# Slot feed-forward: other weight layout, inputs split 128 + 64, outputs moved from SBUF to SBUF

**Profile.** The page is one execution under the profiler, slowest core; times in us unless marked ns, Lnnn a source line. Parts: engine busy times, 40 slices in busy tenths (PEclk is TensorE's granted clock), DMA queues, the critical chain, the costliest instruction groups (busy, mean ns, idle before and its releaser), DMA issues. The chain is left out here.

```text
span 2465.6 us, 35212 instructions
## 1 busy us (share of the span) xinstructions
PE 1952.5 (79%) x13660; PEld 1211.8 (49%) x13660; DVE 1533.3 (62%) x2742; ACT 848.9 (34%) x1336; POOL 580.6 (24%) x455
## 2 busy tenths in 40 slices
PE   5956867675665867667589999999999999994596
PEld 5722322222223534344366666666666667663485
DVE  3757989989965211111367787777777777774232
ACT  3014535343423100000145454555545454541010
POOL 0005454534521000000113132323222222323101
PEclk9977777887786978778789999999999999996698
DMA  6010000000008999951300011011101110101584
GB/s 181 1 33 0 0 0 1 0 0 0 1 0 225 259 249 252 240 109 41 79 2 25 16 40 40 11 31 40 40 2 40 40 40 1 40 2 40 166 254 133
DMA packets 55751, 164.74 MB, mean 67 GB/s; under 512 B 12150, under 2 KB 28842, under 8 KB 54858
## 3 DMA queue, kind: packets, MB, share of 16 engines
q1 hardware_dynamic: 46122, 123.26, 19.5%
q10 hardware_dynamic: 8704, 37.75, 5.9%
q0 software_dynamic: 768, 1.57, 0.2%
HBM read 153.32 MB, written 9.24 MB: 66 GB/s over the span
## 5 line engine op out<-in xcount | busy, mean ns | idle before, releaser
L1734 PE MATMUL enc_g<-s_enc_h1T,s_enc_w 96*128 96x512 f32 x576 | 262.5, 606 | 15.7 <-ACT s_enc_h1T L1564 15.7
L514 POOL TENSOR_TENSOR s_mam_dbu<-s_mam_dtu,s_mam_b 128x1536 f32<-128x1536 f32 x64 | 221.3, 3461 | 190.2 <-ACT s_mam_b L562 109.9
L815 DVE TENSOR_TENSOR_SCAN s_mam_state<-mam_da,s_mam_dbu 128x512 f32<-128x512 f32 x192 | 220.5, 1204 | 46.4 <-ACT mam_da L602 23.6
L1521 POOL TENSOR_TENSOR s_enc_var<-s_enc_var,s_enc_neg_half 128x2 f32<-128x2 f32 x96 | 67.1, 699 | 744.2 <-DVE s_enc_var L1858 744.2
L704 PE MATMUL mam_y<-s_mam_hc,s_kept_ident 128*128 128x512 f32 x384 | 222.2, 725 | 0.7 <-DVE s_mam_hc L821 0.7
L602 ACT ACTIVATE mam_da<-s_mam_dt,s_mam_decay 128x480 f32<-128x480 f32 x192 | 124.0, 660 | 251.1 <-DVE s_mam_state L815 244.4
L1744 PE MATMUL enc_g<-s_enc_w,s_enc_gT 128*128 128x192 f32 x1152 | 199.7, 330 | 1.0 <-ACT s_enc_gT L1602 0.9
L1810 DVE TENSOR_SCALAR s_enc_kbd<-s_enc_kT,s_kept_head_rows 96x512 f32<-96x512 f32 x192 | 187.0, 1041 | 15.7 <-ACT s_enc_kT L1572 15.7
L1744 PEld LDWEIGHTS enc_g<-s_enc_w,s_enc_gT 128*128 128x128 f32 x1152 | 185.9, 190 | 6.1 <-issue 2.1
L1670 PE MATMUL enc_g<-s_enc_hT,s_enc_w_qkv 96*96 96x512 f32 x384 | 173.6, 606 | 17.8 <-ACT s_enc_hT L1564 11.8
L1734 PEld LDWEIGHTS enc_g<-s_enc_h1T,s_enc_w 96*128 96x128 f32 x576 | 106.8, 192 | 146.7 <-issue 146.7
(11 more groups left out here) (324 smaller groups left out, 3643.9 us busy)
## 6 DMA issues: line engine op xcount, KB each, us to landing
s_ffn_w<-ffn_w SPq DMA_DIRECT2D x32, 1152.0 KB
s_ffn_w<-ffn_w ACTq DMA_DIRECT2D x32, 1152.0 KB, 23.1
s_enc_w<-enc_w SPq DMA_DIRECT2D x24, 576.0 KB, 8.6
s_moe_wi<-moe_wi SPq DMA_DIRECT2D x23, 576.0 KB, 5.9
s_moe_wo<-moe_wo SPq DMA_DIRECT2D x23, 576.0 KB, 5.3
s_tok_x<-x_grid SPq DMA_DIRECT2D x6, 1296.0 KB, 12.1
s_enc_rows<-enc_rows SPq DMA_DIRECT2D x12, 576.0 KB, 6.6
s_enc_w_qkv<-enc_w_qkv SPq DMA_DIRECT2D x12, 432.0 KB, 3.8
```

The costliest lines, as they stand in the source:

```text
L514: nc.gpsimd.tensor_tensor(dbu[s % 2][:, :, :], dtu[n % 2][:, :, :], b_sb[s % 2][:, :].unsqueeze(1).broadcast_to([P, CI, HTOK]), ALU.mult). ...
L815: nc.vector.tensor_tensor_scan(state[s % 2][:, c, :], da_bank[q % 2][:, :], dbu[s % 2][:, c, :], 0.0, ALU.mult, ALU.add).then_inc(scanned, 1)
L1521: nc.gpsimd.tensor_tensor(v, v, half[:, 0:1].broadcast_to([P, 2]), ALU.pow).then_inc(rstd1_ready if first else rstd2_ready, 1)
L1734: mm = nc.tensor.matmul(ring.bank(use)[:, :], w_1[f // 2 % 2][:, j, m * P:(m + 1) * P], h1T[:, j, :], start=(j == 0), stop=(j == 1))
```

**Timings so far.**

| what | value |
|---|---|
| time, median of three runs | 2452.25 us |
| the profiled execution's own time | 2467.43 us |
| its span | 2465.6 us |
| TensorE matmul busy, whole span | 1952.5 us (79%) |
| first and last start of a product of `fc1` (L1151) | 786.4 and 1078.8 us |
| `fc1`: busy, idle before it for a DMA | 120.5 us, 68.1 us |
| output copies of the pairs (L1273): idle before them for the store of `y2` | 220.3 us |
| store of `y2`, issue to landing, median in the stretch 860 to 1000 us | 33.8 us |
| DMA traffic in that stretch | 34.50 MB, mean 246 GB/s |

**Reference program.**

```python
def _L0_ffn_ref(x, slots, scale, fc1_weight, fc1_bias, fc2_weight, fc2_bias, norm_weight):
    xn = _rms_norm(x, norm_weight, RMS_EPS)
    tok = _l2_normalize(xn)
    sl = _l2_normalize(slots) * scale[:, None]
    logits = jnp.einsum('sd,btd->bst', sl, tok)
    dispatch_w = jax.nn.softmax(logits, axis=-1)
    combine_w = jax.nn.softmax(logits, axis=-2)
    y = jnp.einsum('btd,bst->bsd', xn, dispatch_w)
    y = jnp.einsum('sio,bsi->bso', fc1_weight, y) + fc1_bias
    y = jax.nn.gelu(y, approximate=False)
    y = jnp.einsum('sio,bsi->bso', fc2_weight, y) + fc2_bias
    out = jnp.einsum('bsd,bst->btd', y, combine_w)
    return out
```

**Change tried.**

- Both weights are laid out anew on the host, so that a pair's `w1` and `w2` are each one run of 9 KB for each of the 128 partitions. Inputs 0 to 127 of a slot are on the 128 partitions; inputs 128 to 191 are on 64 partitions, once for each half of the hidden columns.
- `fc1` of a pair has four products over 128 inputs, four over 64 inputs and four of one row that add the bias (`ones` times `b1`), of 384 columns each. Before it had eight of 512 or 256 columns over 97 or 96 rows.
- SyncE issues all loads and stores of the loop; two small loads bring a pair's bias.
- A pair's outputs go from `y2` straight to four partitions of `y2s`, as 128 pieces of 768 bytes. `THROUGH_DRAM` is 0, so no pair goes through memory. The pairs are taken in the order 0, 4, 8, ..., 28, 1, 5, ...
- The slots' order on the partitions of `y2s`, `comb2` and `b2` follows.

```diff
 PAIRS_IN = 5
 Y_BUFS = 3
 HTILES = HT
-CHUNKS = (8, 16, 24, 29, NPAIR)
+GROUPS = 4
+ORDER = [i + c for c in range(GROUPS) for i in range(0, NPAIR, GROUPS)]
+GPAIRS = NPAIR // GROUPS
+FH = F // 2
+THROUGH_DRAM = 0
+REST = D - P
...
-        w1 = [sb(f"ffn_w1_{i}", [HD2 + 1, 2, 2, F]) for i in range(PAIRS_IN)]
+        w1 = [sb(f"ffn_w1_{i}", [P, 3, F]) for i in range(PAIRS_IN)]
+        b1 = [sb(f"ffn_b1_{i}", [P, 2, FH]) for i in range(PAIRS_IN)]
+        ones = sb("ffn_ones", [P, IMG])
...
-        yT = sb("ffn_yT", [HD2 + 1, 2, SLOTS, IMG])
+        yT = sb("ffn_yT", [P, 2, SLOTS, IMG])
...
-            src = rounds[q % 2][r][0:HD2, :].rearrange("p (m t a s) -> p m t a s", m=2, t=2, a=2)[:, m]
-            out = yT[0:HD2, m, :, :].rearrange("p s (a b r) -> p b a s r", a=2, r=4)[:, 2 * q:2 * q + 2, :, :, r]
+            src = rounds[q % 2][r].rearrange("p (m t a s) -> p m t a s", m=2, t=2, a=2)[:, m]
+            out = yT[:, m, :, :].rearrange("p s (a b r) -> p b a s r", a=2, r=4)[:, 2 * q:2 * q + 2, :, :, r]
             return out, src
...
             def load_w1(p):
                 c = p % PAIRS_IN
                 need(sp, fc1_done, p - PAIRS_IN + 1)
-                src = a["ffn_w1"][2 * p:2 * p + 2, :, :].rearrange("s (p k) f -> p s (k f)", k=2)
-                sp.dma_start(w1[c][0:HD2, :, :, :].rearrange("p s k f -> p s (k f)"), src).then_inc(w1_in[c], 16)
-                sp.dma_start(w1[c][HD2:HD2 + 1, :, 0, :], a["ffn_b1"][2 * p:2 * p + 2, :].unsqueeze(0)).then_inc(w1_in[c], 16)
+                sp.dma_start(w1[c][:, :, :].rearrange("p k f -> p (k f)"), a["ffn_w1"][ORDER[p], :, :]).then_inc(w1_in[c], 16)
+                for h in range(2):
+                    sp.dma_start(b1[c][h * IMG:h * IMG + 1, :, :].rearrange("p s f -> p (s f)"), a["ffn_b1"][ORDER[p], h:h + 1, :]).then_inc(w1_in[c], 16)
+
+            def load_w2(p):
+                c = p % PAIRS_IN
+                need(sp, fc2_done, p - PAIRS_IN + 1)
+                sp.dma_start(w2[c][:, :, :, :].rearrange("p s c d -> p (s c d)"), a["ffn_w2"][ORDER[p], :, :]).then_inc(w2_in[c], 16)
+
+            y2s_rows = y2s[:, :, :].rearrange("p b d -> p (b d)")
 
             def store(p):
                 sp.wait_ge(y2_ready, p + 1)
-                sp.dma_start(y_dram[2 * p:2 * p + 2, :, :].rearrange("s b d -> (s b) d"), y2[p % Y_BUFS][:, :]).then_inc(y_out[p % Y_BUFS], 16)
-
-            def collect(lo, hi):
-                for c in range(Y_BUFS):
-                    sp.wait_ge(y_out[c], 16 * len(range(c, hi, Y_BUFS)))
-                for par in range(2):
-                    rows = slice(par * SLOTS + 2 * lo, par * SLOTS + 2 * hi)
-                    sp.dma_start(y2s[rows, :, :], y_dram[2 * lo:2 * hi, par * HIMG:(par + 1) * HIMG, :]).then_inc(y_in, 16)
+                src = y2[p % Y_BUFS][:, :]
+                if p < THROUGH_DRAM:
+                    out = y_dram[ORDER[p]:P:NPAIR, :].rearrange("q (b d) -> q b d", d=D)
+                    sp.dma_start(out, src).then_inc(y_out[p % Y_BUFS], 16)
+                else:
+                    out = y2s[ORDER[p]:P:NPAIR, :, :]
+                    sp.dma_start(out, src).then_inc(y_out[p % Y_BUFS], 16)
+
+            def collect(c):
+                for i in range(Y_BUFS):
+                    sp.wait_ge(y_out[i], 16 * len(range(i, (c + 1) * GPAIRS, Y_BUFS)))
+                sp.dma_start(y2s_rows[c:P:GROUPS, :], y_dram[c:P:GROUPS, :]).then_inc(y_in, 16)
 
             for p in range(PAIRS_IN):
                 load_w1(p)
+                load_w2(p)
             for p in range(NPAIR + 2):
                 if p + PAIRS_IN < NPAIR:
                     load_w1(p + PAIRS_IN)
                 if p >= 2:
+                    if p - 2 + PAIRS_IN < NPAIR:
+                        load_w2(p - 2 + PAIRS_IN)
                     store(p - 2)
-                    for lo, hi in zip((0,) + CHUNKS, CHUNKS):
-                        if p == min(hi + 3, NPAIR + 1):
-                            collect(lo, hi)
+                    c, after = divmod(p - 2, GPAIRS)
+                    if after == 2 and 1 <= c <= THROUGH_DRAM // GPAIRS:
+                        collect(c - 1)
...
-                for m in range(2):
-                    for t in range(2):
-                        for r in range(4):
-                            rows = slice(r * 32, (r + 1) * 32)
-                            at = (2 * m + t) * P
-                            mm = nc.tensor.matmul(rounds[q % 2][r][0:HD2, at:at + P], xn[rows, 2 * q + t, m:D:2],
+                for t in range(2):
+                    for r in range(4):
+                        rows = slice(r * 32, (r + 1) * 32)
+                        mm = nc.tensor.matmul(rounds[q % 2][r][:, t * P:(t + 1) * P], xn[rows, 2 * q + t, 0:P],
+                                              disp2[rows, 2 * q + t, :, :].rearrange("p a s -> p (a s)"), start=True, stop=True)
+                for t in range(2):
+                    for r in range(4):
+                        rows = slice(r * 32, (r + 1) * 32)
+                        for h in range(2):
+                            mm = nc.tensor.matmul(rounds[q % 2][r][h * 64:(h + 1) * 64, (2 + t) * P:(3 + t) * P], xn[rows, 2 * q + t, P:D],
                                                   disp2[rows, 2 * q + t, :, :].rearrange("p a s -> p (a s)"), start=True, stop=True)
...
-                pe.wait_ge(w1_in[c], 32 * (p // PAIRS_IN + 1))
-                for lo, hi in ((0, 512), (512, F)):
-                    for k, rows in ((0, HD2 + 1), (1, HD2)):
-                        for s in range(2):
-                            mm = nc.tensor.matmul(big[j][s * IMG:(s + 1) * IMG, lo:hi], yT[0:rows, k, 2 * p + s, :], w1[c][0:rows, s, k, lo:hi],
-                                                  start=(k == 0), stop=(k == 1))
+                pe.wait_ge(w1_in[c], 48 * (p // PAIRS_IN + 1))
+                slot = [2 * ORDER[p] + s for s in range(2)]
+                for h in range(2):
+                    for s in range(2):
+                        nc.tensor.matmul(big[j][s * IMG:(s + 1) * IMG, h * 512:h * 512 + FH], yT[:, 0, slot[s], :],
+                                         w1[c][:, s, h * FH:(h + 1) * FH], start=True, stop=False)
+                for s in range(2):
+                    for h in range(2):
+                        rows = slice(h * REST, (h + 1) * REST)
+                        nc.tensor.matmul(big[j][s * IMG:(s + 1) * IMG, h * 512:h * 512 + FH], yT[rows, 1, slot[s], :],
+                                         w1[c][rows, 2, s * FH:(s + 1) * FH], start=False, stop=False)
+                for s in range(2):
+                    for h in range(2):
+                        row = slice(h * IMG, h * IMG + 1)
+                        mm = nc.tensor.matmul(big[j][s * IMG:(s + 1) * IMG, h * 512:h * 512 + FH], ones[row, :], b1[c][row, s, :], start=False, stop=True)
...
-                    mm = nc.tensor.transpose(mid[:, at:at + P], g[j][:, k:F:FC], kept.ident[:, :])
+                    mm = nc.tensor.transpose(mid[:, at:at + P], g[j][:, k * P:(k + 1) * P], kept.ident[:, :])
...
-            pe.wait_ge(y_in, 32 * len(CHUNKS))
+            need(pe, y_in, 16 * (THROUGH_DRAM // GPAIRS))
+            for c in range(Y_BUFS):
+                pe.wait_ge(y_out[c], 16 * len(range(c, NPAIR, Y_BUFS)))
...
+    o["ffn_b2"] = o["ffn_b2"].reshape(NPAIR, 2, 1, D).repeat(2, 2).transpose(1, 2, 0, 3).reshape(P, D)
+    pairs = v["L0_ffn_fc1_weight"].reshape(NPAIR, 2, D, F)
+    main = pairs[:, :, 0:P, :].transpose(0, 2, 1, 3).reshape(NPAIR, P, 2 * F)
+    rest = pairs[:, :, P:D, :].reshape(NPAIR, 2, REST, 2, FH).transpose(0, 3, 2, 1, 4).reshape(NPAIR, 2 * REST, 2 * FH)
+    o["ffn_w1"] = np.concatenate([main, rest], 2)
+    o["ffn_b1"] = v["L0_ffn_fc1_bias"].reshape(NPAIR, 2, 2, FH).transpose(0, 2, 1, 3).reshape(NPAIR, 2, 2 * FH)
+    o["ffn_w2"] = v["L0_ffn_fc2_weight"].reshape(NPAIR, 2, FC, P, D).transpose(0, 3, 1, 2, 4).reshape(NPAIR, P, 2 * FC * D)
```

More of the change, by code:

```diff
@@ L486, in _ @@
             sp.dma_start(rows[:, :, :], a["mam_rows"].partition_broadcast(P)).then_inc(w_sem[2], 16)
-            for dst, name in ((kept.slots[:, :], "ffn_slots"), (kept.scale[:, :], "ffn_scale"), (kept.b2[0:SLOTS, :], "ffn_b2"), (kept.b2[SLOTS:P, :], "ffn_b2")):
+            for dst, name in ((kept.slots[:, :], "ffn_slots"), (kept.scale[:, :], "ffn_scale"), (kept.b2[:, :], "ffn_b2")):
                 sp.dma_start(dst, a[name]).then_inc(kept.ffn_in, 16)
@@ L958, in slot_experts @@
         comb = spare[:, 0:NT * SLOTS].rearrange("p (t s) -> p t s", s=SLOTS)
-        comb2 = spare[:, NT * SLOTS:3 * NT * SLOTS].rearrange("p (t a s) -> p t a s", a=2, s=SLOTS)
+        comb2 = spare[:, NT * SLOTS:3 * NT * SLOTS].rearrange("p (t a s) -> p t a s", a=2, s=SLOTS).rearrange("p t a (s c) -> p t a s c", s=2)
         comb_bd = kept.r[:, :, :].rearrange("p t d -> p (t d)")[:, 0:TOK]
@@ L973, in slot_experts @@
         y_in = sem("ffn_y_in")
```

(26 more changed lines are left out.)

**Predicted.** The prediction took the pair loop as bound by transfers, then by TensorE; 2452 - 77 (loop) - 10 (read-back) + 2 (extra products) = 2367 us, range 2335 to 2415 us.

**After the run.** Run time went down by 2.9%.

The changed kernel takes 2383.49 us, the median of four runs (2380.23 to 2386.72); the kernel before, run beside it, 2455.77 us (2449.2 to 2459.95). The ratio is 0.9708, with a 95% interval of 0.9679 to 0.9737: 72 us less. The two profiled executions have spans of 2384.9 and 2465.6 us, 80.7 us apart.

| stretch, us | before | after | gained |
|---|---|---|---|
| start to the first weight load of the stage | 745.0 | 742.2 | 2.8 |
| to the first product of `fc1` | 41.4 | 38.8 | 2.6 |
| to the last output copy of the loop | 301.0 | 238.0 | 63.0 |
| to the first product of `combined` over `y2s` | 15.8 | 5.6 | 10.2 |
| from there to the end | 1362.5 | 1360.3 | 2.2 |

What follows compares the result with a forecast made beforehand.

Steps and rivals of the forecast that it cites:

- The pair loop is bound by transfers, and what counts is their rate: Pair loop: DMA share 1.02 at only 244 GB/s; at 420 GB/s a pair with its store needs 5.9 us.
- TensorE then becomes the limit, 6 to 7.5 us a pair, 6.8 taken: Pair loop: with faster loads TensorE limits, 6.8 us a pair instead of 9.2, giving 77 us back.
- The way in which the forecast saw the kernel ending slower: Pair loop: a store's 128 small pieces for four partitions hold the single queue, 9.8 us a pair, about 2462 us total.
- The first product keeps its column rounds if the narrow products run four abreast, about 2.7 us: First product of a pair: 2.7 us if 64-row and one-row products run four abreast, 4 us if only two.
- The read-back behind the loop gives back about 10 us: Behind the loop: TensorE's 10.9 us wait goes, as the last store lands during the bias products; about 10 us back.
- Extra products for the inputs cost about 2 us: Products that form yT: the extra ones cost about 2 us.
- The mis-sized term: Pair loop: 32 pairs x 2.4 us give 77 us back.

**Why the prediction was right, and where a step of it missed.**

The main cause of the 72 us is that `w1` used to be loaded to 96 partitions and now goes to 128. Loading it to 96 partitions again, with all the rest of the change kept, gave 2463.1 us, no faster than the kernel before (ratio 1.0014). The kernel before with this one load turned to 128 partitions gave 2370.7 us, where the unchanged one beside it took 2454.6.

- "The pair loop is bound by transfers, and what counts is their rate" was right. The DMA engines were fully busy at 244 GB/s before, and the same busy engines moved 400 to 430 GB/s in most of the loop once that kernel's `w1` went to 128 partitions. The forecast took this from the tokenizer's loads, 407 to 441 GB/s into 128 partitions and 221 into 64. Two tests bear out that partitions count and not the length of the runs: 12 KB runs into 96 partitions took 2464.2 us, and `w2` cut into twice as many runs over 128 partitions took 2383.6, the same as uncut.
- The Trainium skill's page "SBUF — State Buffer", section "Door 1: The DMA port swizzle (why `[64,N]` ≈ `[32,N]`)", says that a transfer's rate depends on how many of 16 ports its partitions reach, that partitions 0 to 63 reach eight, and gives 218 GB/s as the limit for those and 436 for all. This case's loads into 64 and into 128 partitions, at 221 and at 407 to 441 GB/s, come close to both.
- "TensorE then becomes the limit, 6 to 7.5 us a pair, 6.8 taken" is the step that missed. A pair took 7.2 us, inside that range, but the limit was still the transfers: 316 GB/s in mid-loop, TensorE busy for 40 of 50 us. That its size still fell into the range is luck. The forecast had put the store into the sum at the 420 GB/s of the loads. With the same 128 pieces sent to 128 partitions instead of four, the kernel took 2341.6 us and a pair 5.8 us. So a store to four partitions cost at least 1.4 us a pair more (7.2 - 5.8; at least, since TensorE sets the 5.8). The traces show two reasons. Four DMA engines carried the store and not sixteen (each store has four landing signals behind its issue in the trace, and sixteen where it is spread), so each had 32 pieces and not eight: 24 more at 36 ns are 0.9 us. And a piece took 56 ns in the mean and not 36: 32 times 20 ns are 0.6 us. The two add up to 1.5 us, an estimate that leaves out that the pieces of the loads grew as well.
- The four partitions are a multiple of 32 apart. By the port map of the same section of the Trainium skill's page "SBUF — State Buffer" they lie behind two of the 16 ports, 27.2 GB/s each; an estimate from that is 98 KB / 54.4 GB/s = 1.8 us for each store. The 32 pieces of one engine took as much, 32 x 56 ns = 1.8 us, but that does not show the ports to be the whole cause. Sent through memory by four engines too, the same pieces took 36 ns each, 1.2 us together; so where in SBUF they go accounts for the last 0.6 us at most.
- The way in which the forecast saw the kernel ending slower, small pieces for four partitions that hold the single queue, is thus a real cost. It was priced so as to eat the gain (9.8 us a pair) and in fact took a part of it. The three buffers for the outputs were not the cause: with six the kernel took 2382.1 us.
- "The first product keeps its column rounds if the narrow products run four abreast, about 2.7 us": they do, as far as the times tell. At full clock the four products over 64 inputs take 0.88 us and the four of the bias 0.87, where the four over 128 inputs, of as many columns, take 1.46; from first to last 3.1 us, 0.4 more than forecast. The whole step of TensorE is 5.8 us, so 6.8 would have been too much had TensorE been the limit.
- "The read-back behind the loop gives back about 10 us": 10.2 us in the traces. But keeping the outputs on the chip was not a gain as a whole. With all of them through memory again the kernel took 2374.1 us, 9 us less than the changed one: the loop was some 21 us shorter, and a wait of 4 us behind it came back. The shorter pieces of its stores would account for the loop (an estimate: 32 stores x 0.6 us = 20 us). With the store spread over 128 partitions the move on the chip does win, 2341.6 us against 2374.1; but that kernel leaves the outputs in another order than the last products need, so it shows what the destination costs and is not a kernel to use.
- "Extra products for the inputs cost about 2 us": not seen as a loss. The stretch from the first weight load to the first `fc1`, which contains them, became 2.6 us shorter.

The forecast of 2367 us was 16 us too low. The mis-sized term is the loop's: 63 us in the traces and not 77. That is 14 us short. The other stretches gave 17.8 us where 8 were forecast, 10 us more: 5.4 us were gained ahead of `fc1`, where it had put a loss of 2, and 2.2 us behind the stage. The medians lie 8 us less apart (72.3) than the two profiled executions (80.7), and the kernel before, run beside the changed one, took 3.5 us more than the 2452 from which the forecast set out. So the total came as near as it did partly because gains that were not forecast made up for a loop that gave too little.

What stays open is why 96 partitions are as slow as they are. It is not that fewer DMA engines carry the load: the landing signals are as many as for the load to 128 partitions. Each piece lasts longer. In the kernel before, from 790 to 960 us, a 6 KB piece of `w1` took 392 ns in the median, where the shortest took 232; and a 4.6 KB piece of `w2`, which goes to 128 partitions, took 280 ns, against 178 once `w1` was turned, so the slow load holds up the others in flight. As a rate this is a rough estimate: a pair took 9.4 us in the kernel before and 6.4 with the load turned, so the old `w1` cost about 3.0 us more than the new one, which needs 2.8 us at 420 GB/s, and 1.18 MB in 5.8 us is 203 GB/s. It supposes both loops bound by transfers alone, and with the load turned TensorE too was busy for 50.00 us from 850 to 900 us. That is no better than the 221 GB/s of 64 partitions. Three quarters of 420 GB/s would be 315, so the share of partitions filled does not account for it, and no run here told why. The effect of one issuing queue against two wasn't tried by itself either.

**What to carry to other kernels.**

When the DMA engines are fully busy and the rate is far below what another transfer of the same program reaches, look at which partitions the transfer fills before its bytes or its run length; a load that can be cut for 128 partitions should be, even if the products must then be cut 128 + 64. A small transfer deserves the same look, and a second one at how many DMA engines it is shared out to: 96 KB into four partitions, 4% of the traffic, carried by four engines, cost this loop a fifth of its time. And replacing a trip through memory by a move on the chip is worth testing by itself: here it lost 9 us in the shape that the change gave it.

**What the hardware showed that I had not expected.**

- Stores of 98 KB among loads of 1.18 MB each lowered the whole queue from 412 to 316 GB/s when they went to four partitions and not to 128. The rate fell by 23% and the DMA share by 12% (1.01 to 0.89), so about half of the loss is idle time of DMA engines and half is counted as busy time. The first fits a store that only four of the sixteen engines carry, the second pieces that last longer (a store's 56 ns against 36, a load's 409 against 360, in the mean).
- A store through memory was carried by four engines as well where it was written in four blocks of 32 pieces, and by sixteen in the kernel before, where it was written as 128 rows: five landing signals against sixteen for the same 96 KB.
- Read-backs from memory into groups of 16 partitions slow the queue in another way: mostly 171 to 223 GB/s for some ten microseconds, where the loads around them run at 400 to 430, while the DMA share stays at 0.8 or more. Their 24 KB pieces took 2174 ns in the median from 790 to 960 us, against 921 for those of the read-backs into 32 partitions, four apart.
- The issue of a load can itself block. In the changed kernel the issue of a `w1` load took SyncE 4.1 us in the median and 7.6 at most, with the spread store 0.35 and 0.50. The rows are from the view of the tile, with min/median/max in ns, first of the changed kernel and then of the one with the spread store:

```profile
L1006 SPq DMA_DIRECT2D s_ffn_w<-ffn_w x32: 328/4146/7633, 742.2 to 979.2; - x32
```

```profile
L1006 SPq DMA_DIRECT2D s_ffn_w<-ffn_w x32: 328/352/503, 744.1 to 935.5; - x32
```

  While it blocks, the stores and loads behind it in the program of the same engine are not issued: the `w1` issue that began at 890.4 us took 7.6 us, and the next load's issue began at 898.1.
